# Deformable convolution on one Trainium2 core: offsets loaded earlier in the sync queue, and ScalarE's wait for them placed later

## The chip, the cores and the metric

The kernel runs on one core of a Trainium2 chip. The metric is device time in microseconds (us) of one execution. A core has TensorE (PE in the profile, with PEld for its weight loads), VectorE (DVE), ScalarE (ACT), GpSimd (POOL) and SyncE (SP). Here almost every transfer is issued by SP, as one list in a fixed order, and is carried out by the core's 16 DMA engines.

## The reference

All tensors are float32, 8 images of 32 channels, 112x112 pixels. Two blocks follow each other. The second holds the change:

```python
x = x + L0_conv(_gn(x), ...)      # 3x3 conv, 1x1 conv, batch norm, clip
x = x + L1_conv(_gn(x), ...)      # deformable convolution, below

offset = conv2d(x, w_off, b_off, STRIDE, PAD)       # 18 planes: dy, dx for each of 9 taps
for k in range(K * K):
    ki, kj = divmod(k, K)
    py = base_y[None, :, None] + ki * DIL + off[:, k, 0]
    px = base_x[None, None, :] + kj * DIL + off[:, k, 1]
    samples.append(bilinear_sample(x_t, py, px))    # four neighbours, weighted
out = jnp.einsum('kbhwc,ock->bohw', jnp.stack(samples), weight.reshape(O, C, K * K))
```

## The kernel before, in words

128 partitions hold 4 images x 32 channels, so the 8 images are two groups. The first block and the convolution that makes the offsets take the time up to about 660 us. The rest is the sampling loop, and there the change lies.

The loop has 29 units (DU), each of 8 output rows. A unit has two halves in x, so there are 58 steps t = 2*unit + h. For every step a small dense matrix, the hats, says how each sample is mixed from its neighbourhood. The work of one unit passes over all engines:

- SP loads the unit's offsets from DRAM to o_back, two buffers (load_offsets, line 498: four DMAs).
- ACT makes from them the parts relu(-d), |d| and relu(d) (reach, line 810: three passes for each half, so six for a unit; the wait in front of them is wait_reach, line 817). It does so three units ahead: work_ahead(unit), line 887, works on unit and interleaves the six passes for unit+3 with it.
- POOL completes and multiplies them to weights for four images (complement, line 707; weigh, line 714), two units ahead (ahead, line 740).
- SP stores the weights to DRAM (store_weights, line 507: two DMAs for each image) and reads them back in another layout, a half at a time, to the tile rows (load_rows, line 519: four DMAs). There is one rows tile, so next_rows(t), line 532, waits until PE has placed the rows of step t and then loads those of t+1. weights_stored, line 527, waits until all of a unit's weights have landed in DRAM.
- PE runs, for each step (step and prepare, lines 1406 to 1440): sample(0), sample(1), sample(2) (line 1369), turn (line 1348), and then three times place_hats (line 1355) and convolve_samples (line 1381). place_hats(0) needs the rows. sample(2) needs sample(0) copied out of PSUM.
- ACT and DVE each copy half of what PE leaves in PSUM (copy_samples, copy_hats, copy_turned; on ACT lines 829 to 843).

In program order ACT's work(unit) (line 881) is, for each half: three copy_samples, then lay(t+1), which is copy_turned and three times copy_hats(j), each followed by more(j). work_ahead passes the reach pass as more.

What SP does for a unit stands in serve(unit, a, more, g), line 559. The order is written out by hand: weights_stored(unit+1); next_rows(2*unit+1), which loads the rows of step 2*unit+2; load_x1; load_strip; store_weights(unit+2) for two images; next_rows(2*unit+2), which loads the rows of step 2*unit+3; store_weights(unit+2) for the other two images; the wait for the finished output (summed); store_out; and, in units 0 to 24, a wait until the passes over unit+2 are done (reach_ready) and load_offsets(unit+4). Every wait holds back everything behind it in this list. The offsets of units 0 to 3 are loaded ahead of the loop, those of unit 3 on line 604.

Of the kernel before, what the change touches and what calls it, by code (L numbers as in the profile page):

```python
# [49 lines left out]
NJ = 3  # L50
# [9 lines left out]
HALVES = -(-(W + LY) // (LX * NW))  # L60
# [73 lines left out]
def some(view, start, *dims):  # L134

    first = view[:, start:]
    return bass.AP(tensor=first.tensor, offset=first.offset, ap=[first.ap[0], *([step, n] for step, n in dims)])


def build(nc, x, wbin, w1x1, params, woff, wdef, ident, spread, place,  # L140
          inside, diag, select, pixel, firsts, from_end, out):
    with ExitStack() as ctx:
        def sb(name, shape, dt=F32):
            return ctx.enter_context(nc.sbuf_tensor(name, shape, dt))

        def sem(name):
            return ctx.enter_context(nc.semaphore(name))
# [43 lines left out]
        reach = sb("reach", [UP, UNITS, BX])  # L191
# [47 lines left out]
        reaches = [mixing[0:OBACK, 0:NJ * 2 * IB * BOTH].rearrange("p (j a n) -> p j a n", j=NJ, a=2), reached[:]]  # L239
# [65 lines left out]
        reach_ready = sem("reach_ready")  # L305
# [14 lines left out]
        waits_over = sem("waits_over")  # L320
# [105 lines left out]
        def _(sp):  # L426
# [67 lines left out]
            def load_strip(unit, a):  # L494
                src = g1_dram[:, bass.ds(unit * RU * PITCH, STRIP)]
                sp.dma_start(strips[:, a, :], src).then_inc(strip_landed[a], 16)

            def load_offsets(unit, a):
                src = l_dram[0:1, bass.ds(unit * RU * OROW, RU * OROW)]
                for q in range(2):  # L500
                    for ly in range(LY):
                        own, first = (q * LY + ly) * NPAIR * TAPS, (q * NPAIR * LY + ly) * TAPS
                        sp.dma_start(o_back[own:own + NPAIR * TAPS, a, 0:OBLK], bass.AP(  # L503
                            tensor=src.tensor, offset=src.offset + first * OBLK,
                            ap=[[LY * OROW, NPAIR], [OBLK, TAPS], [1, OBLK]])).then_inc(offsets_in[a], 16)

            def store_weights(unit, images_of):
                own = w_dram[bass.ds(unit * HALVES, HALVES), :, :, :]
                for b in images_of:
                    sp.wait_ge(weight_ready, IB * unit + b + 1)  # L510
                    sp.sem_inc(waits_over, 1)
                    for h in range(HALVES):
                        sp.dma_start(own[h, b, :, :].rearrange("j (p n) -> p j n", n=PART),  # L513
                                     weight[:, b, :, :, h * PART:(h + 1) * PART].rearrange(
                                         "p y x n -> p (y x) n")).then_inc(weight_stored[b], 16)
# [11 lines left out]
            def weights_stored(unit):  # L527
                for stored in weight_stored:
                    sp.wait_ge(stored, 16 * HALVES * (unit + 1))
                    sp.sem_inc(waits_over, 1)  # L530

            def next_rows(t):
                sp.wait_ge(place_done, JOBS * (t + 1))
                sp.sem_inc(waits_over, 1)
                load_rows(t + 1)

            def load_x1(unit, a):
                for h in range(2):
                    sp.dma_start(x1_back[h * 2 * C:(h + 1) * 2 * C, a, :].rearrange("p (q n) -> p q n", q=IP),
                                 x1_pairs[:, :, bass.ds((unit * RU + h * HALF) * PITCH, HALF * PITCH)]).then_inc(  # L540
                                     x1_landed[a], 16)

            def store_out(unit, a, g=None):

                for h in range(2):
                    pair = unit * QUADS + 2 * h - 1
                    src = out_sb[h * 2 * C:(h + 1) * 2 * C, a, :].rearrange("p (q n) -> p q n", q=IP)
                    if g is not None:
                        own, skip, n = g, 0, 2
                    else:  # L550
                        good = [p for p in (pair, pair + 1) if 0 <= p < G * NR and p % NR < NR - 1]
                        if not good:
                            sp.sem_inc(out_stored[a], 16)
                            continue
                        own, skip, n = good[0] // NR, good[0] - pair, len(good)
                    dst = out_pairs[:, own * IP:(own + 1) * IP, bass.ds((pair + skip - own * NR) * LY * W, n * LY * W)]
                    sp.dma_start(dst, src[:, :, skip * LY * W:(skip + n) * LY * W]).then_inc(out_stored[a], 16)  # L557

            def serve(unit, a, more, g=None):
                if more >= 1:  # L560
                    weights_stored(unit + 1)
                    next_rows(HALVES * unit + 1)
                    load_x1(unit + 1, 1 - a)
                if more >= 2:
                    sp.wait_ge(window_ready, 2 * HALVES * (unit + 1))
                    sp.sem_inc(waits_over, 1)
                    load_strip(unit + 2, a)
                    store_weights(unit + 2, range(IP))
                if more >= 1:
                    next_rows(HALVES * unit + 2)  # L570
                else:
                    sp.wait_ge(place_done, JOBS * HALVES * DU)
                    sp.sem_inc(rows_landed, 64)
                if more >= 2:
                    store_weights(unit + 2, range(IP, IB))
                sp.wait_ge(summed, HALVES * (unit + 1) + 1)
                sp.sem_inc(waits_over, 1)
                store_out(unit, a, g)
                if more >= 4:
                    sp.wait_ge(reach_ready, HALVES * NJ * (unit + 3))  # L580
                    sp.sem_inc(waits_over, 1)
                    load_offsets(unit + 4, a)

            sp.wait_ge(x1_ready, BUFS + G * NCH)
            sp.wait_ge(g1_stored[0], 16)
# [23 lines left out]
            for unit in range(2):  # L609
                serve(unit, unit, DU)  # L610
            with sp.Fori(0, (middle_unit - 2) // 2) as j:
                for a in range(2):
                    serve(2 * j + a + 2, a, DU, 0)
            for unit in range(middle_unit, middle_unit + 2):
                serve(unit, unit % 2, DU)
# [138 lines left out]
        def _(act):  # L754
# [55 lines left out]
            def reach(unit, a, reached, h, j):  # L810
                kind, scale = ((ACT.Relu, -1.0), (ACT.Abs, 1.0), (ACT.Relu, 1.0))[j]
                src = some(o_back[:, a, :], h * HALF_W, (OPITCH, 2 * IB), (1, LX), (LX, NW))
                dst = some(reached.rearrange("p j a n -> p (j a n)"), j * 2 * IB * BOTH + h * PART,
                           (BOTH, 2 * IB), (NW, LX), (1, NW))
                nc.scalar.activation(dst, src, kind, scale=scale).then_inc(reach_ready, 1)  # L815

            def wait_reach(unit, a, weighed):
                act.wait_ge(offsets_in[a], 64 * (unit // 2 + 1))
                if not isinstance(weighed, int) or weighed > 0:
                    act.wait_ge(weight_ready, IB * weighed)  # L820
                act.sem_inc(waits_over, 1)
# [7 lines left out]
            def copy_samples(t, i):  # L829
                act.wait_ge(samp_done, NS * t + i + 1)  # L830
                src, dst = samples_of(i, 0)
                nc.scalar.copy(dst, src).then_inc(samp_act, 1)  # L832
# [42 lines left out]
            def lay(t, more=lambda j: None):  # L875
                copy_turned(t)
                for j in range(JOBS):
                    copy_hats(t, j)
                    more(j)

            def work(unit, a, more=lambda h, j: None):
                for h in range(HALVES):
                    for i in range(NS):
                        copy_samples(HALVES * unit + h, i)
                    lay(HALVES * unit + h + 1, lambda j: more(h, j))

            def work_ahead(unit, a):
                wait_reach(unit + 3, 1 - a, unit + 2)
                work(unit, a, lambda h, j: reach(unit + 3, 1 - a, reaches[1 - a], h, j))

            act.wait_ge(g1_stored[1], 16)
            lay(0)
            act.wait_ge(conv_done, BUFS + 2 * G * NCH)
            reach_of(2, 0, reaches[0], 0)
            in_pairs(act, 0, DU - 3, work_ahead)
            for unit in range(DU - 3, DU):
                work(unit, unit % 2)
# [657 lines left out]
```

## Time and profile before

| what | value |
|---|---|
| three runs | 1947.69, 1944.44, 1931.9 us; median 1944.44 |
| the profiled execution | 1940.74 us |
| its span, from the first to the last instruction | 1938.9 us |
| busy share of the span | PE 69%, DVE 48%, POOL 35%, ACT 30% |
| mean granted clock of TensorE | 0.835 of full |
| moved by DMA | 201.73 MB, mean 104 GB/s |

A busy share is a mean over stages that have different limits, so the table says little on the loop by itself. The rows further down come from views of the trace: groups of instructions, one tile's instructions with who waited for them, instructions in order of time, and busy time by stretch. A line such as "17.42 <-DMA o_back<-l_scratch" in square brackets is the idle time of that engine before the instruction, and what ended it. Lines L... are those of the kernel.

### The profile page before, as it was taken

To read this page: it belongs to the slowest core of one execution; us is meant where nothing else is said; L and a number is where in the kernel's file an instruction comes from. 1 tells how busy PE (TensorE), PEld (TensorE's weight loads), DVE (VectorE), ACT (ScalarE), POOL (GpSimd) and SP (SyncE) were. 2 spreads that over 40 slices of the span, in tenths; PEclk is the share of its full clock that TensorE was granted. 3 is DMA by queue.
4 is the path that set the end of the run, shared out by engine and by line. 5 is a ranking of instruction groups with operands and counts; after the bars stand their busy time and mean duration, and the time that the engine had idled before them with its cause. 6 is when DMAs were issued, how large, how long until landed. Compare 5 with 4: busy or idle time off the path is not lost.

```text
span 1938.9 us, 71586 instructions
## 1 busy us (share of the span) xinstructions
PE 1335.5 (69%) x30612; PEld 818.6 (42%) x30613; DVE 922.7 (48%) x1215; ACT 580.6 (30%) x755; POOL 681.8 (35%) x510
## 2 busy tenths in 40 slices
PE   1999992499699756666655666666555666666952
PEld 1554551133233344454444444455444444444731
DVE  5566545766344334444433334444333344444772
ACT  1000002221101234444333334444333344434422
POOL 3554540464286123333222223333222233333300
PEclk9999996799799777887777777788777777878985
DMA  9600004555525644455554444455454444545610
GB/s 255 237 0 0 0 0 143 178 165 163 204 56 151 162 101 89 96 119 98 103 99 100 91 90 88 93 119 109 99 103 92 90 88 90 116 99 106 133 30 7
DMA packets 227595, 201.73 MB, mean 104 GB/s; under 512 B 182804, under 2 KB 202350, under 8 KB 227314
## 3 DMA queue, kind: packets, MB, share of 16 engines
q1 hardware_dynamic: 226450, 186.93, 42.2%
q10 hardware_dynamic: 528, 13.70, 1.7%
q0 software_dynamic: 592, 0.83, 0.2%
q8 instruction: 8, 0.13, 0.0%
q14 instruction: 17, 0.14, 0.0%
HBM read 101.90 MB, written 99.52 MB: 104 GB/s over the span
## 4 chain that ended last, share of the span: by engine, by line
PE 49%; DMA 21%; SPq 18%; issue 5%; DVE 4%; ACT 2%; ACTq 1%; DVEq 0%; POOL 0%; POOLq 0%
PE ps L1326 24%; PE ps L1388 9%; PE ps L1366 9%; DMA images<-w_scratch 8%; DMA o_back<-l_scratch 8%; SPq L513 8%; SPq L523 3%; PE ps L1378 3%; PE ps L1351 3%; SPq L503 3%; SPq L557 2%; DMA early<-in_x 1%; DMA l_scratch<-mixing 1%; ACT images L832 1%; DMA images<-in_x 1%
## 5 line engine op out<-in xcount | busy, mean ns | idle before, releaser
L1326 PE MATMUL ps<-mixing,kernels 128*128 128x448 f32 (+1 forms) x1344 | 520.8, 551 | 118.6 <-POOL mixing L680 113.2
L1378 PE MATMUL ps<-images,early 32*32 32x108 f32 x18560 | 284.3, 278 | 398.6 <-ACT images L832 380.6
L1378 PEld LDWEIGHTS ps<-images,early 32*32 32x32 f32 x18560 | 235.5, 107 | 453.5 <-issue 441.9
L1326 PEld LDWEIGHTS ps<-mixing,kernels 128*128 128x128 f32 (+1 forms) x1344 | 227.7, 170 | 410.5 <-issue 282.9
L1155 DVE COPY images<-ps 128x648 f32<-128x648 f32 x174 | 158.0, 908 | 487.1 <-PE ps L1378 482.6
L680 POOL TENSOR_TENSOR mixing<-images 128x560 f32 (+1 forms) x224 | 274.0, 1255 | 302.4 <-PE ps L1326 131.6
L703 POOL COPY windows<-strips 128x640 f32<-128x640 f32 x116 | 81.7, 736 | 819.3 <-PE ps L1351 812.4
L832 ACT COPY images<-ps 128x648 f32<-128x648 f32 x174 | 131.1, 769 | 559.1 <-DMA o_back<-l_scratch 439.9
L1388 PE MATMUL ps<-images,w 64*64 64x224 f32 x4176 | 257.2, 379 | 0.0
L1160 DVE COPY images<-ps 128x720 f32<-128x720 f32 x177 | 160.7, 908 | 133.9 <-PE ps L1366 133.2
L1388 PEld LDWEIGHTS ps<-images,w 64*64 64x64 f32 x4176 | 149.6, 140 | 83.8 <-issue 51.7
L1366 PE MATMUL ps<-images,place_sb 18*64 18x180 f32 x5664 | 174.3, 359 | 12.8 <-DMA images<-w_scratch 10.4
L782 ACT ACTIVATE early<-ps,chan 128x448 f32<-128x448 f32 (+1 forms) x56 | 35.4, 632 | 474.8 <-PE ps L1326 456.6
L983 DVE TENSOR_TENSOR early<-early,ps 128x448 f32<-128x448 f32 (+1 forms) x112 | 64.4, 615 | 233.0 <-PE ps L1326 233.0
L837 ACT COPY images<-ps 128x720 f32<-128x720 f32 x177 | 144.2, 815 | 101.4 <-PE ps L1366 100.9
L721 POOL TENSOR_TENSOR images<-reached 72x1080 f32<-72x1080 f32 x60 | 148.7, 2496 | 13.6 <-DMA w_scratch<-images 10.2
L721 POOL TENSOR_TENSOR images<-mixing 72x1080 f32<-72x1080 f32 x56 | 138.7, 2496 | 3.7 <-POOL mixing L710 3.7
L1366 PEld LDWEIGHTS ps<-images,place_sb 18*64 18x64 f32 x5664 | 107.8, 146 | 73.7 <-issue 71.9
L947 DVE BATCH_NORM_STATS2 stats<-images (+1 forms) x168 | 95.7, 618 | 30.4 <-DMA images<-in_x 17.3
L1351 PE MATMUL ps<-ident_sb,windows 128*128 128x128 f32 x590 | 101.7, 335 | 2.7 <-DVE mixing L989 2.5
L815 ACT ACTIVATE reached<-o_back 72x480 f32<-72x480 f32 x90 | 97.4, 1093 | 2.2 <-DMA o_back<-l_scratch 2.2
L1351 PEld LDWEIGHTS ps<-ident_sb,windows 128*128 128x128 f32 x590 | 85.5, 175 | 18.1 <-issue 18.1
(103 smaller groups left out, 748.9 us busy)
## 6 DMA issues: line engine op xcount, KB each, us to landing
w_scratch<-images SPq DMA_DIRECT2D x232, 151.9 KB
images<-w_scratch SPq DMA_DIRECT2D x232, 151.9 KB
strips<-g_scratch SPq DMA_DIRECT2D x29, 581.0 KB, 7.2
kernels<-x_scratch SPq DMA_DIRECT2D x58, 232.0 KB, 6.5
x_scratch<-images SPq DMA_DIRECT2D x28, 464.0 KB, 2.8
images<-in_x SPq DMA_DIRECT2D x8, 1568.0 KB, 15.1
early<-in_x SPq DMA_DIRECT2D x28, 448.0 KB, 3.7
out<-mixing SPq DMA_DIRECT2D x55, 224.0 KB, 3.9
```

Of the source, the lines that this page charges most:

```text
L513: sp.dma_start(own[h, b, :, :].rearrange("j (p n) -> p j n", n=PART), weight[:, b, :, :, h * PART:(h + 1) * PART].rearrange("p y x n -> p ...
L680: nc.gpsimd.tensor_tensor(mixed[:, a, i, :].rearrange("p (r x) -> p r x", r=LINES), lines(images, g, n, one), lines(images, g, n, other), ...
L721: nc.gpsimd.tensor_tensor(weight[:, b, :, :, :], some(flat, (IB + b) * BOTH, (0, NJ), (step, NJ), (1, BOTH)), some(flat, b * BOTH, (step, ...
L832: nc.scalar.copy(dst, src).then_inc(samp_act, 1)
L837: nc.scalar.copy(dst, src).then_inc(hats_act, 1)
L1155: nc.vector.tensor_copy(dst, src).then_inc(samp_dve, 1)
L1160: nc.vector.tensor_copy(dst, src).then_inc(hats_dve, 1)
L1326: mm = pe.matmul(conv_ps[a][0:m, i, :], kernel, mixed[:, a, i, ky * W // 2:ky * W // 2 + HALFC], start=(ky == 0), stop=(ky == 2))
L1351: mm = pe.transpose(ps[:, 4 + w // 4, w % 4 * P:(w % 4 + 1) * P], windows[:, w, :, :].rearrange("p g q -> p (g q)"), ident_sb[:])
L1366: mm = pe.matmul(dst, place_sb[r, lx, :], moving, start=True, stop=True)
L1378: mm = pe.matmul(dst, turned[q, w, c], hats[q, at:at + SLOTS], start=True, stop=True)
L1388: mm = pe.matmul(ps[c, 6 + q, 0:acc_n], w3[r, k, :], some(sampled[r, :], k * LINE + (half * HALF + ky) * PART + kx, (PART, HALF), (1, HALF ...
```

## The change

SP issues load_offsets(unit+4), with the wait in front of it, directly behind next_rows(2*unit+2), ahead of the second store_weights, the wait for summed, and store_out. ACT's wait_reach for unit+3 moves from the start of work_ahead to the place right in front of the first of the six passes, behind copy_samples of the first half, copy_turned and copy_hats(0).

```diff
@@ serve(unit, a, more, g)
                 else:
                     sp.wait_ge(place_done, JOBS * HALVES * DU)
                     sp.sem_inc(rows_landed, 64)
+                if more >= 4:
+                    sp.wait_ge(reach_ready, HALVES * NJ * (unit + 3))
+                    sp.sem_inc(waits_over, 1)
+                    load_offsets(unit + 4, a)
                 if more >= 2:
                     store_weights(unit + 2, range(IP, IB))
                 sp.wait_ge(summed, HALVES * (unit + 1) + 1)
                 sp.sem_inc(waits_over, 1)
                 store_out(unit, a, g)
-                if more >= 4:
-                    sp.wait_ge(reach_ready, HALVES * NJ * (unit + 3))
-                    sp.sem_inc(waits_over, 1)
-                    load_offsets(unit + 4, a)
@@ ScalarE
             def work_ahead(unit, a):
-                wait_reach(unit + 3, 1 - a, unit + 2)
-                work(unit, a, lambda h, j: reach(unit + 3, 1 - a, reaches[1 - a], h, j))
+                def ahead(h, j):
+                    if h == 0 and j == 0:
+                        wait_reach(unit + 3, 1 - a, unit + 2)
+                    reach(unit + 3, 1 - a, reaches[1 - a], h, j)
+
+                work(unit, a, ahead)
```

## Rows read from the trace of the kernel before

**Rows 1.** The page: the chain that ended last, share of the span by engine

```profile
PE 49%; DMA 21%; SPq 18%; issue 5%; DVE 4%; ACT 2%; ACTq 1%; DVEq 0%; POOL 0%; POOLq 0%
```

**Rows 2.** One tile, o_back: who waited for it (us, times)

```profile
  ACT images L832: 439.9, 26
```

**Rows 3.** In order of time, from unit to unit: start, us, engine, line, operation, idle before

```profile
1226.06 1.75 SPq L523 DMA_DIRECT2D images<-w_scratch  x4
...
1236.82 3.27 SPq L503 DMA_DIRECT2D o_back<-l_scratch  x4
1245.08 1.49 ACT L832 COPY images<-ps 128x648 f32<-128x648 f32 x2 [17.42 <-DMA o_back<-l_scratch]
...
1245.92 1.96 PE L1378 MATMUL ps<-images,early 32*32 32x108 f32 x96 [15.17 <-ACT images L832]
...
1250.14 1.51 PE L1366 MATMUL ps<-images,place_sb 18*64 18x180 f32 x32
...
1257.95 1.77 SPq L523 DMA_DIRECT2D images<-w_scratch  x4
```

**Rows 4.** SP in order of time: loads of rows, first and last of 25 units

```profile
707.65 1.38 SPq L523 DMA_DIRECT2D images<-w_scratch  x4
...
735.73 1.39 SPq L523 DMA_DIRECT2D images<-w_scratch  x4
...
748.20 1.38 SPq L523 DMA_DIRECT2D images<-w_scratch  x4
...
1733.87 1.41 SPq L523 DMA_DIRECT2D images<-w_scratch  x4
...
1746.58 1.39 SPq L523 DMA_DIRECT2D images<-w_scratch  x4
...
1776.55 1.39 SPq L523 DMA_DIRECT2D images<-w_scratch  x4
```

**Rows 5.** SP in order of time, unit 25, the first without a load of offsets

```profile
1789.17 1.38 SPq L523 DMA_DIRECT2D images<-w_scratch  x4
...
1802.25 1.39 SPq L523 DMA_DIRECT2D images<-w_scratch  x4
...
1814.99 1.38 SPq L523 DMA_DIRECT2D images<-w_scratch  x4
```

**Rows 6.** PE in order of time: the first placements of those two halves

```profile
1797.01 0.87 PE L1366 MATMUL ps<-images,place_sb 18*64 18x180 f32 x32 [0.27 <-DMA images<-w_scratch]
...
1809.76 0.87 PE L1366 MATMUL ps<-images,place_sb 18*64 18x180 f32 x32 [0.50 <-DMA images<-w_scratch]
```

**Rows 7.** SP's waits, 1795 to 1804 us: us in total, times, longest

```profile
SPq L530 <- DMA w_scratch<-images: 2.5, 1, 2.5
SPq L534 <- PE ps L1366: 0.2, 1, 0.2
```

**Rows 8.** Busy time by stretch; last three columns: granted clock, DMA share, GB/s

```profile
1233.00:1234.00 1.00, 0.00 (x0) 0.00 (x0) 0.00 (x0) 0.00 (x0) 0.00 (x0) 1.00 0.74 121
...
1235.00:1236.00 1.00, 0.00 (x0) 0.00 (x0) 0.00 (x0) 0.00 (x0) 0.00 (x0) 0.53 0.90 141
...
1241.00:1242.00 1.00, 0.00 (x0) 0.00 (x0) 0.00 (x0) 0.00 (x0) 0.00 (x0) 0.50 0.13 52
```

**Rows 9.** DMA issues of the loop: times, KB each

```profile
o_back<-l_scratch SPq DMA_DIRECT2D x80, 65.2 KB
```

**Rows 10.** Start of the loop by stretch: rows loaded directly behind offsets (issued 676.0, 673.2)

```profile
686.00:687.00 1.00, 1.00 (x77) 0.83 (x52) 0.00 (x0) 0.31 (x1) 0.00 (x0) 0.50 0.15 38
687.00:688.00 1.00, 1.00 (x35) 0.68 (x29) 0.33 (x1) 0.33 (x1) 0.00 (x0) 0.50 0.02 9
```

**Rows 11.** The chain, start of the loop and unit of rows 3: start, us, what

```profile
675.24 9.29 DMA o_back<-l_scratch
...
689.88 0.80 PE ps L1366 x32
...
1239.46 5.34 DMA o_back<-l_scratch
```

## The prediction

> **What bounds the kernel now.** I read the page's chain of work first: PE has only 49% of it, DMA 21% and SP's queue 18% [rows 1]. So the core often waits for a transfer and for the list that issues it, and PE, busy 69% of the span, is no bound. The second view is the tile o_back with who waited for it: ACT, at its copy of samples (L832), 26 times and 439.9 us, 16.9 us each [rows 2]. There is one such wait ahead of each of units 0 to 25, the units that run work_ahead.
>
> The third view is one unit in order of time [rows 3]. ACT stands at the head of its unit for 17.42 us, though the samples that it should copy are there, and PE's next sample waits 15.17 us for that copy. The offsets come late because SP issues them last in a unit: the rows at 1226.06, then weights and output, the offsets at 1236.82; ACT goes on at 1245.08. I cut a unit at SP's loads of rows. **Half A** runs from the load at 1226.06 to the one at 1257.95, 31.89 us, and holds the stall. **Half B** is the rest, up to the next unit's half A, and has none.
>
> From the load at 707.65 to the one at 1776.55 there are 25 halves A and 24 halves B, 1068.9 us [rows 4]. The first half B is 735.73 to 748.20 = 12.47, the last 1733.87 to 1746.58 = 12.71; the 24 make 302.1 us. The halves A then make 766.8, 30.67 each.
>
> **What takes its place on the PE side.** What a unit is without the stall is shown by unit 25, which loads no offsets, and the unit behind it, ahead of which ACT waits for none: half A is 1789.17 to 1802.25 = 13.08 us, half B 1802.25 to 1814.99 = 12.74 [rows 5]. PE places rows at 1797.01 and again at 1809.76, with waits of at most 0.5 us in front [rows 6]. So 13.08 is what the removed stall alone would leave.
>
> **The SP side.** The edit adds and drops no instruction. Four DMAs and one wait move in front of four weight stores (with two waits for POOL), the wait for summed, and two output stores. The moved wait asks for the passes over unit+2, which ACT ended one unit earlier, and from which the weights already stored in this serve were made; I cost it at nothing. If it were not met, all of that list would slip with it. The output leaves some 3 us later; add_up, which needs its buffer, comes a unit later. Issue time stays: from 1226.06 to the end of the offsets' issue at 1240.09 it is 14.03 us [rows 3]. With some 0.5 us of waits and register work ahead of the next load, SP alone needs 14.5 us for a half A.
>
> **The DMA side decides.** In unit 25 SP stands 2.5 us in weights_stored, and only 0.2 us after it for PE [rows 7]. The landing of the weights is therefore already as late as PE: about 12.85 us behind the load of rows. Whatever goes in front of those weights delays them, and the next load of rows, by the time for which it holds the engines that they use. While offsets move alone, the DMA share is 0.13 of 16, which is two engines, at 52 GB/s; with weights alone it is 0.74, which is twelve [rows 8]. A set of offsets is 4 x 65.2 KB [rows 9], at 52 GB/s 5.0 us; with its start I take 5.2 us on two engines.
>
> Do the weights need those two? The start of the loop has a load that was put behind offsets [rows 10]. Rows were issued at 676.0, directly behind the offsets. The offsets landed at 684.5 [rows 11]; the share is still 0.15 from 686 to 687, and 0.02 after it. So a part of the rows, on two engines, waited until the offsets were through. I read it as one line for each engine, served in order. Rows thus use the offsets' engines. That weights do too is my inference: they use twelve of sixteen and leave only four.
>
> The Trainium skill has a rule on this ("DMA: Bandwidth & Descriptors", section "Why a DMA increments its semaphore by 16 and not by 1"): a transfer issued from this queue is cut over the largest number of engines, at most 16, that divides the slowest dimension of both sides, and takes the lowest-numbered ones. By that, offsets sit on engines 0 and 1, which weights and rows use as well, and the half A of the next paragraph follows; by the shares alone they could sit on engines that weights leave free, and half A would be rival 1's. The rows at the start of the loop agree with the rule, for rows at least.
>
> **The sum.** New half A = 13.08 + 5.2 = 18.3 us. The added term is at least 14.5 - 13.08 = 1.4 us (SP's issue; less is excluded, since SP must issue the four DMAs within it). It is at most 5.2 + 3.95 = 9.2 us: at the loop's start, beside a load of rows, the offsets took 9.29 us to land, and in the loop, almost alone, 5.34 [rows 11]. I take 5.2, since in the new order they run when the rows are in, beside weights on other engines, which is nearer to the case alone.
>
> Saved: 25 x (30.67 - 18.3) = 309 us. Half B goes from 12.57 to the 12.74 of unit 25, where the queue is as full as it will be: 24 x 0.17 = 4 us lost. Unit 0 gains little, for its offsets are not moved: the rows behind them end at 687 [rows 10], and PE places them at 689.88 now [rows 11], so about 2 us. The sum is 307 us off 1940.74, that is **1634 us**. The profiled execution lies 3.7 us under the median of the runs, so I give 1635.
>
> **ACT's new wait.** Count from the start of half A. Rows are in at 7.84 us (1789.17 to 1797.01) [rows 5, 6]; copy_hats(0) is done near 9.7. Offsets follow the rows for 5.2 us and land at about 13, so ACT waits some 3 us. Behind it stand one pass and copy_hats(1), which PE needs for its third placement. That ends at about 16 instead of 13, ahead of the weights at 18.1, so it costs nothing under that cover; without the cover half A would be 16. PE then samples and turns until about 23, and its rows come at 18.3 + 7.5 = 25.8.
>
> **The rivals.**
> (1) The move is free: offsets are hidden, and half A ends with SP's issue at 14.5 us. Saved 25 x 16.17 = 404, with the small terms 402: 1538 us. For it: weights leave four engines free [rows 8]. Against it: the rows' wait behind offsets [rows 10] and a queue whose landing SP already waits for [rows 7]. The Trainium skill speaks for this outcome ("DMA: Bandwidth & Descriptors", section "Rules for kernel authors"): issue a DMA early, wait for it late, and its cost lies beside compute. Here the trace agrees in so far as the late issue stalls ACT for 16.9 us. Chance 0.13.
> (2) Offsets beside other transfers take the long time of the loop's start: half A 13.08 + 9.2 = 22.3, saved 209 - 2: 1734 us. For it: 9.29 us once [rows 11]. Against it: that was beside a load of rows. Chance 0.10.
> (3) TensorE's clock falls in the new gaps, as it does in the stall (0.53 of full in 1235 to 1236, when PE had been idle since 1245.92 - 15.17 = 1230.75) [rows 3, 8]; a placement then takes 1.51 us for 0.87 [rows 3, 6]. From first placement to the next load of rows that makes 1257.95 - 1250.14 = 7.81 us, against 1814.99 - 1809.76 = 5.23. On 24 halves B it costs 2.58 us each: 1635 + 62 = 1697. Against it: PE's gap of 2.8 us, where it is 15 now. Chance 0.10.
> (4) Slower than before: the two engines fall so far behind that weights land later than the stall ended. The place is weights_stored; it decides from 30.67 - 13.08 = 17.6 us of offsets on them in each half A. The longest seen is 9.29. At 20 us it would be 1941 + 60 = 2001. Chance 0.03.
> (5) The change does nothing, since ACT stands as long at its new place: offsets issued 8 us earlier would have to land no earlier. 1941 us; chance 0.02.
>
> **How the numbers follow.** The forecast of 1635 has 0.62. For the range I take half A between 15.3 and 21.5: 1635 - 75 = 1560 and 1635 + 80 = 1715. That leaves out (1), (4), (5) and the far end of (2), about 2 in 10. A measurement of this kernel can tell about 1% from no change; faster by more than that 0.95, within it 0.02, slower 0.03.
>
> **What would show it.** Right: ACT's wait for o_back at L832 gone, and one of some 3 us in front of the passes (L815); SP waiting at L530 in every unit of the loop; loads of rows 18.3 and 12.7 us apart by turns; a clock of 1.0 in most of the loop. Wrong: a half A near 14.5 (rival 1) or above 21; SP waiting at L534, for PE, in place of L530, which would put ACT's new wait or the clock on the path (rival 3); or a wait at L815 of the old length (rival 5).

## The result, and the profile after

The changed kernel takes 1612.59 us (median of 4 runs, 1611.43 to 1613.07), the kernel before on the same chip 1940.72 (4 runs, 1931.9 to 1947.69): 328 us less, a ratio of 0.831 (95% interval 0.8273 to 0.8348). The profiled execution has a span of 1611.1 us and a mean granted clock of 0.916, where that of before had 1938.9 and 0.835. The forecast was 1635, with a range of 1560 to 1715.

The changed kernel is some lines longer, so PE's and DVE's lines have moved by four: its sample is now L1382, the turn L1355, the placement L1370, the convolution L1392. Lines of SP and ACT are as before.

The page's chain that ended last, by engine, against [rows 1]. The transfers' share has grown only because the span is shorter: 21% of 1938.9 us and 25% of 1611.1 are both some 400 us. What has left the chain is mostly PE's part, some 210 us, and SP's, some 75.

```profile
PE 46%; DMA 25%; SPq 17%; issue 6%; DVE 4%; ACT 1%; POOL 1%; ACTq 1%; DVEq 0%; POOLq 0%
```

The tile o_back, what its readers waited for, and who waited for it (us, times), against [rows 2]: the wait at L832 is gone. What is left stands in front of the passes, 61.4 us in 22 waits, 2.8 us each. Four more in the same place are put down to POOL.

```profile
  DMA o_back<-l_scratch: 61.4, 22
  POOL images L721: 11.7, 4
...
  ACT reached L815: 32.3, 11
  ACT mixing L815: 29.1, 11
```

One unit in order of time, against [rows 3]: start, us, engine, line, operation, idle before.

```profile
1027.95 1.77 SPq L523 DMA_DIRECT2D images<-w_scratch  x4
...
1040.69 1.75 SPq L523 DMA_DIRECT2D images<-w_scratch  x4
1042.80 3.25 SPq L503 DMA_DIRECT2D o_back<-l_scratch  x4
1046.39 6.76 SPq L513 DMA_DIRECT2D w_scratch<-images  x4
...
1053.22 1.07 ACT L815 ACTIVATE reached<-o_back 72x480 f32<-72x480 f32 x1 [2.87 <-DMA o_back<-l_scratch]
...
1055.12 1.09 PE L1370 MATMUL ps<-images,place_sb 18*64 18x180 f32 x32 [2.29 <-ACT images L837]
...
1057.64 1.77 SPq L523 DMA_DIRECT2D images<-w_scratch  x4
```

Half B is 1040.69 - 1027.95 = 12.74 us here, half A 1057.64 - 1040.69 = 16.95. Over the 25 halves A and 24 halves B (cut as in [rows 4]) the means are 17.32 and 12.73, where before had 30.67 and 12.59. That closes the account: 25 x 13.35 - 24 x 0.14 = 330 us, and the two spans differ by 327.8. Over these halves (709 to 1448 us) the granted clock is 0.95 in the mean, where before had 0.79 (708 to 1776).

What SP waits for between 740 and 1400 us, some 22 units: us in total, times, longest. Both stand once in each unit: the wait for weights (35.1 / 22 = 1.6 us) at the end of half A, the one for PE (1.2 us) at the end of half B, where the chain goes through PE's third placement. In unit 25 of before SP stood 2.5 us for weights and then 0.2 us for PE, which came last there [rows 7].

```profile
SPq L530 <- DMA w_scratch<-images: 35.1, 22, 2.0
SPq L534 <- PE ps L1370: 26.2, 22, 4.2
```

The chain at the end of the half A shown above: start, us, what. The weights' third store took SP 3.07 us to issue, where the second took 0.35; then the weights land at 1057.21 and the rows are issued next. PE's third placement had ended at 1056.21, so PE was done only 1 us before the weights.

```profile
1046.92 0.35 SPq L513
...
1047.60 3.07 SPq L513
1050.85 6.36 DMA w_scratch<-images
...
1057.30 0.06 SPq L533
```

Busy time by stretch in that half A; the last three columns are granted clock, DMA share and GB/s. At the end of that third store's issue (1047.60 + 3.07 = 1050.67) the share is 0.13 at 52 GB/s, which is what offsets alone gave in [rows 8], worth two engines of 16. The offsets are in when ACT goes on at 1053.22; from 1055 on, with weights and output moving, the share is above 0.9. In the last row PE runs at half its clock, after its own gap of 2.29 us.

```profile
1050.00:1051.00 1.00, 1.00 (x32) 0.62 (x32) 1.00 (x2) 0.35 (x1) 1.00 (x2) 1.00 0.13 52
...
1055.00:1056.00 1.00, 0.88 (x32) 0.57 (x32) 0.00 (x0) 0.95 (x1) 1.00 (x1) 0.82 0.98 206
1056.00:1057.00 1.00, 1.00 (x20) 0.61 (x16) 0.74 (x1) 0.74 (x2) 0.34 (x1) 0.50 0.91 236
```

### The profile page after: what moved, and what is told of

Same layout as the page of the kernel before. It is cut to its first block, busy times and chain, and to the rows that moved or that the text cites. A ratio compares the mean times of both kernels' runs of the same rounds, so it can differ in the third digit from the quotient of the medians.

```text
span 1611.1 us, 71586 instructions
## 1 busy us (share of the span) xinstructions
PE 1298.0 (81%) x30612; PEld 796.9 (49%) x30613; DVE 925.7 (57%) x1215; ACT 580.9 (36%) x755; POOL 680.6 (42%) x510
## 4 chain that ended last, share of the span: by engine, by line
PE 46%; DMA 25%; SPq 17%; issue 6%; DVE 4%; ACT 1%; POOL 1%; ACTq 1%; DVEq 0%; POOLq 0%
PE ps L1330 29%; DMA images<-w_scratch 9%; DMA w_scratch<-images 8%; SPq L513 7%; PE ps L1392 6%; PE ps L1370 6%; SPq L503 4%; SPq L523 4%; PE ps L1382 2%; DMA o_back<-l_scratch 2%; DMA early<-in_x 2%; DMA l_scratch<-mixing 1%; DMA images<-in_x 1%; DMA g_scratch<-images 1%; PE ps L1355 1%
## 5 line engine op out<-in xcount | busy, mean ns | idle before, releaser
L1382 PE MATMUL ps<-images,early 32*32 32x108 f32 x18560 | 281.1, 273 | 17.5 <-issue 7.0
L1382 PEld LDWEIGHTS ps<-images,early 32*32 32x32 f32 x18560 | 241.2, 106 | 71.2 <-issue 59.8
L1392 PE MATMUL ps<-images,w 64*64 64x224 f32 x4176 | 257.6, 379 | 0.0
L1370 PE MATMUL ps<-images,place_sb 18*64 18x180 f32 x5664 | 161.9, 337 | 99.2 <-ACT images L837 55.6
L832 ACT COPY images<-ps 128x648 f32<-128x648 f32 x174 | 133.7, 769 | 188.3 <-PE ps L1382 185.8
L1392 PEld LDWEIGHTS ps<-images,w 64*64 64x64 f32 x4176 | 149.6, 139 | 79.3 <-issue 47.8
L1370 PEld LDWEIGHTS ps<-images,place_sb 18*64 18x64 f32 x5664 | 102.2, 136 | 153.0 <-issue 152.9
L721 POOL TENSOR_TENSOR images<-reached 72x1080 f32<-72x1080 f32 x60 | 148.3, 2490 | 14.5 <-DMA w_scratch<-images 11.1
L951 DVE BATCH_NORM_STATS2 stats<-images (+1 forms) x168 | 95.7, 618 | 30.4 <-DMA images<-in_x 17.3
L815 ACT ACTIVATE mixing<-o_back 72x480 f32<-72x480 f32 x84 | 90.7, 1085 | 34.6 <-DMA o_back<-l_scratch 29.1
L1355 PE MATMUL ps<-ident_sb,windows 128*128 128x128 f32 x590 | 76.6, 277 | 5.5 <-issue 2.6
```

Of the source, the lines that this page charges most:

```text
L721: nc.gpsimd.tensor_tensor(weight[:, b, :, :, :], some(flat, (IB + b) * BOTH, (0, NJ), (step, NJ), (1, BOTH)), some(flat, b * BOTH, (step, ...
L1370: mm = pe.matmul(dst, place_sb[r, lx, :], moving, start=True, stop=True)
L1382: mm = pe.matmul(dst, turned[q, w, c], hats[q, at:at + SLOTS], start=True, stop=True)
L1392: mm = pe.matmul(ps[c, 6 + q, 0:acc_n], w3[r, k, :], some(sampled[r, :], k * LINE + (half * HALF + ky) * PART + kx, (PART, HALF), (1, HALF ...
```

## The experiments

The expectations speak of theory Q: bytes on two engines, in front of the weights, set half A. The others are rivals: SP's issue (I), ACT's new wait (W), one part of the change alone being enough (A, S), the clock (C), and what else their texts name.

All means are of 25 halves A and 24 halves B; times are medians, ratios those to the kernel before on the same chip with their 95% intervals. e1, e2, e6 and e10 share runs of the kernel before at 1945.14 us, e3, e5, e8 and e7 others at 1943.41, and the last three some at 1904.34; these three are therefore compared by ratio, or among themselves. There are two runs of each experiment, and four of e7, e11, e12 and e13. The halves are those of the profiled run, which took 1586.24 us in e6, 1587.48 in e7 and 1585.34 in e12.

```
                     half A  half B   us       ratio
before               30.67   12.59   1940.72
the change           17.32   12.73   1612.59  0.831  (0.8273 to 0.8348)
e1_act_only          22.60   13.22   1758.32  0.9049 (0.8984 to 0.9115)
e2_sp_only           24.70   12.55   1797.4   0.925  (0.9175 to 0.9326)
e6_nine_engines      15.15   13.87   1595.53  0.8211 (0.8083 to 0.8339)
e10_spare            16.70   15.00   1656.46  0.8525 (0.8461 to 0.8589)
e3_issue_only        14.34   12.68   1540.84  0.7929 (0.7898 to 0.7961)
e5_no_offsets        14.03   12.60   1528.98  0.7868 (0.7824 to 0.7913)
e8_behind_weights    20.60   13.39   1717.84  0.884  (0.8806 to 0.8874)
e7_pool_issues       13.13   16.05   1574.55  0.8092 (0.8053 to 0.8131)
e12_turn_twice       13.45   15.46   1577.15  0.8268 (0.821 to 0.8327)
e11_pool_eight       13.12   14.14   1539.65  0.8104 (0.803 to 0.8178)
e13_eight_twice      13.38   14.27   1549.55  0.8142 (0.8084 to 0.8199)
```

### One part of the change at a time

e1 takes ScalarE's half of the diff alone: the wait moves behind the first copies, the offsets stay last in SP's list.

```
             def work_ahead(unit, a):
-                wait_reach(unit + 3, 1 - a, unit + 2)
...
+                    if h == 0 and j == 0:
+                        wait_reach(unit + 3, 1 - a, unit + 2)
```

> Only ScalarE's wait is moved; SP loads the offsets last in a unit, as before. Theory Q (two engines: in the changed kernel the loads of rows wait for weights, which stand behind offsets on the two engines that carry these): the weights land as in unit 25, but the offsets land some 18 to 19 us behind the load of rows, ACT waits at its first pass till then, and PE's third placement ends near 22: half A 22, 25 x (22 - 17.3) = 118 us over the changed kernel, about 1730. Rival A (ACT's moved wait alone is what helps, the place in SP's list does not matter): about 1613.

Measured 1758.32 us, half A 22.60. Two waits of e1, 740 to 1400 us: us in total, times, longest. ACT stands 9.3 us (83.9 / 9) in front of its passes, and SP waits for PE behind it; weights are no longer waited for.

```profile
ACT reached L815 <- DMA o_back<-l_scratch: 83.9, 9, 10.3
...
SPq L534 <- PE ps L1370: 177.4, 37, 9.9
```

e2 takes SP's half alone: offsets behind the rows, ScalarE's wait still at the head of its unit.

```
+                if more >= 4:
+                    sp.wait_ge(reach_ready, HALVES * NJ * (unit + 3))
+                    sp.sem_inc(waits_over, 1)
+                    load_offsets(unit + 4, a)
                 if more >= 2:
                     store_weights(unit + 2, range(IP, IB))
...
```

> Only the load of offsets is moved in SP's list; ScalarE waits at the head of its unit, as before. Theory Q: offsets land about 12.7 us behind the load of rows, ACT copies the samples then, and from that copy to the next load of rows it takes 11.2 to 12.9 us (1245.08 to 1257.95 before): half A about 24.5, 1613 + 25 x 7.2 = 1793. Rival S (the place in SP's list is what helps, ACT's wait can stay): about 1613.

Measured 1797.4 us, half A 24.70. The old wait is still there, shortened from 16.9 to 11.5 us:

```profile
ACT images L832 <- DMA o_back<-l_scratch: 207.3, 18, 12.1
```

Neither half gives the whole. Of the 13.35 us saved in a half A, ScalarE's edit alone gives 8.07 and SP's alone 5.97; together these make 14.04, so they very nearly add.

### Where in SP's list

e8 puts the offsets one step further back, behind the weights instead of in front of them.

```
+                if more >= 2:
+                    store_weights(unit + 2, range(IP, IB))
                 if more >= 4:
...
                     load_offsets(unit + 4, a)
-                if more >= 2:
-                    store_weights(unit + 2, range(IP, IB))
```

> SP loads the offsets behind the second store of weights, ahead of the output: the change, one step later in the list. Theory Q: the weights land as in unit 25, at 12.85, but the offsets only near 18, and ACT's wait then sets half A: pass, copy_hats(1) and the third placement end near 21: 1613 + 25 x 3.7 = 1705. Rival L (only the place ahead of the output counts, since ACT has slack): half A 14.5 to 15, about 1550.

Measured 1717.84 us, half A 20.60. The tile o_back in e8: ACT's waits for it are 7.2 us each, where the change has 2.8, and SP waits for PE alone. Behind the weights, offsets cost more through ACT than they cost through the weights when in front.

```profile
  DMA o_back<-l_scratch: 186.3, 26
```

### The bytes, their engines, or the issue

e3 keeps every DMA of the loop and its issue, but each moves 4 numbers of a row instead of all, so the passes work on old offsets beyond those four. The tile's side of the DMA is cut to the same four, and the last two lines are the loop's call.

```
-                            ap=[[LY * OROW, NPAIR], [OBLK, TAPS], [1, OBLK]])).then_inc(offsets_in[a], 16)
+                            ap=[[LY * OROW, NPAIR], [OBLK, TAPS], [1, n]])).then_inc(offsets_in[a], 16)
...
-                    load_offsets(unit + 4, a)
+                    load_offsets(unit + 4, a, 4)
```

> In the loop each of the four DMAs of offsets moves 4 numbers of a row in place of 907; the rest of o_back keeps the offsets of earlier units. The same four DMAs are issued at the same place, with almost no bytes. Theory Q (weights stand behind the bytes of offsets on two engines): half A falls from 17.3 to SP's 14.5; PE then goes ahead of its rows in half B, and where its clock falls in that gap half B takes 15 in place of 12.7: 1543 at full clock in half B, 1600 with the clock down in every one. Rival I (SP's issue time sets half A): half A stays at 17.3, 1613.

Measured 1540.84 us, half A 14.34. SP still waits for weights more than for PE (740 to 1300 us):

```profile
SPq L530 <- DMA w_scratch<-images: 57.2, 35, 2.9
SPq L534 <- PE ps L1370: 22.8, 20, 2.6
```

e5 issues nothing in the loop; the passes of later units use the offsets of units 2 and 3.

```
-                    load_offsets(unit + 4, a)
+                    sp.sem_inc(offsets_in[a], 64)
```

> In the loop no offsets are loaded at all (SP raises the semaphore itself); the passes use the offsets of units 2 and 3 again. The price of the load in its new place, issue and bytes together. Theory Q: half A is that of unit 25, 13.1, half B 12.7: 1613 - 25 x 4.2 = 1508. Against issue_only it prices the issue alone: theory Q 25 x 1.4 = 35 us between the two; rival I some 80 us (3.3 us of issue in each half A).

Measured 1528.98 us. The issue of 100 DMAs thus costs some 11.9 us in all (1540.84 - 1528.98), about what e5's two runs lie apart (1523.47 and 1534.48), and their bytes 71.8 (1612.59, from the first comparison, less 1540.84). Rival I, which asked for some 80 us of issue, is out. But half A came to 14.03, where unit 25 of before had 13.08 [rows 5]: about 1 us that has nothing to do with offsets. Of it, 0.70 us lie ahead of the first placement, which comes 8.54 us after the load of rows, for 7.84 in that unit [rows 5, 6]. And 13.08 is one half of one run: half A of unit 25 took 13.55 us in the changed kernel and 13.61 in e5.

e10 takes away ACT's wait and keeps the bytes: the loop's DMAs go, from the same place in the list and on the same shapes, to a spare tile that nobody reads; the passes use the offsets of units 2 and 3, as in e5.

```
+        spare = sb("spare", [OBACK, 1, OBLK + 1])
+        spare_in = sem("spare_in")
...
-                    load_offsets(unit + 4, a)
+                    sp.wait_ge(spare_in, 64 * (unit + 1))
+                    sp.sem_inc(offsets_in[a], 64)
+                    load_offsets(unit + 4, a, spare, spare_in)
```

> The loop's offsets go to a spare buffer that nobody reads, by the same four DMAs at the same place in SP's list; the passes use the offsets of units 2 and 3 again and wait for no load. So the two engines are as busy as in the changed kernel, and ACT's wait is gone. Theory Q (weights behind offsets): half A stays at 17.3, less at most the 1 us between PE's end and the next load of rows: 1590 to 1613. Rival W (ACT's new wait sets half A): half A falls to SP's 14.5 to 15, about 1550.

Measured 1656.46 us: half A stays, at 16.70, so ACT's wait sets at most 0.6 us of it, and W is out. What was missed is half B, 15.00 for 12.73. Two waits of e10, 740 to 1400 us, then SP and PE in order of time, from one load of rows to the next:

```profile
PE ps L1377 <- DMA images<-w_scratch: 86.6, 34, 4.6
...
SPq L538 <- PE ps L1377: 70.5, 21, 5.5
```

```profile
1017.90 1.77 SPq L527 DMA_DIRECT2D images<-w_scratch  x4
...
1020.39 1.28 PE L1362 MATMUL ps<-ident_sb,windows 128*128 128x128 f32 x10
1025.04 1.24 PE L1377 MATMUL ps<-images,place_sb 18*64 18x180 f32 x32 [3.36 <-DMA images<-w_scratch]
1026.21 2.52 PE L1399 MATMUL ps<-images,w 64*64 64x224 f32 x24
...
1030.80 0.87 PE L1377 MATMUL ps<-images,place_sb 18*64 18x180 f32 x32
...
1031.96 1.75 SPq L527 DMA_DIRECT2D images<-w_scratch  x4
```

PE no longer stops for ACT in half A, so it is through with its turn (1020.39 + 1.28 = 1021.67) 3.4 us before its rows land, and then its convolution takes 2.52 us for 1.37. The pause itself costs nothing: in the 24 halves B, PE places rows 7.25 us after their load is issued, and 7.26 in the changed kernel. What grows is the time from there to the next load, 7.75 us for 5.48, in which PE works in part at half its clock. The low clock was moved from a place where weights hid it to one where nothing does.

e6 spreads the same bytes differently: the source is walked with the nine taps outermost instead of the two pairs. Rows of offsets thereby land in permuted places, so the passes work on offsets of the wrong taps.

```
-                            ap=[[LY * OROW, NPAIR], [OBLK, TAPS], [1, OBLK]])).then_inc(offsets_in[a], 16)
+                            ap=[[OBLK, TAPS], [LY * OROW, NPAIR], [1, OBLK]] if wide else
+                            [[LY * OROW, NPAIR], [OBLK, TAPS], [1, OBLK]])).then_inc(offsets_in[a], 16)
```

> In the loop the source of each load of offsets is walked tap first, then row pair; it lands the rows of offsets on other partitions, so the offsets used are permuted. Same four DMAs, same bytes, same number of packets, but a slowest dimension of 9 in place of 2. Theory Q: spread over nine engines the offsets occupy each for some 1.2 us in place of 5, weights land some 4 us earlier, and half A ends at SP's own 14.5 to 15: 1613 - 25 x 2.5 = 1550. Rival I (SP's issue time sets half A): no change, 1613. Rival W (ACT's new wait sets half A): the wait shrinks too, so also about 1550.

Measured 1595.53 us, half A 15.15: 2.17 us less for the same bytes from the same place. ACT's wait is gone here too; against e10, which has none either, half A is 1.55 us less. The 25 halves A take 14.2 to 16.2 us, those of the change 16.6 to 17.9, so they are told apart; the times of the two kernels, by their ratios, are not. The Trainium skill ("DMA: Bandwidth & Descriptors", section "Why a DMA increments its semaphore by 16 and not by 1") has a transfer from this queue cut over the largest number up to 16 that divides the slowest dimension of both sides. By that, 2 and 18 give two engines, 9 and 18 give nine, and the fall of half A agrees with it; the 52 GB/s of the lone offsets (above) agrees for the two.

Time missed the expectation by 45 us, of which 27 lie in half B, which rose to 13.87 (24 x 1.14); it is about 12.5 us in half of the units, 14 to 17 in the others. PE in order of time in one of the long ones, every line from the turn on:

```profile
783.48 1.28 PE L1356 MATMUL ps<-ident_sb,windows 128*128 128x128 f32 x10
787.00 0.87 PE L1371 MATMUL ps<-images,place_sb 18*64 18x180 f32 x32 [2.24 <-DMA images<-w_scratch]
787.80 1.74 PE L1393 MATMUL ps<-images,w 64*64 64x224 f32 x24
789.47 1.50 PE L1371 MATMUL ps<-images,place_sb 18*64 18x180 f32 x32
790.90 2.52 PE L1393 MATMUL ps<-images,w 64*64 64x224 f32 x24
793.35 1.50 PE L1371 MATMUL ps<-images,place_sb 18*64 18x180 f32 x32
794.78 2.52 PE L1393 MATMUL ps<-images,w 64*64 64x224 f32 x24
```

The same stretch by time (granted clock, DMA share, GB/s last): the clock goes from 1.00 to 0.50 after the pause, and behind the fall each placement with its convolution takes 3.9 us instead of 2.1. As in e10, rows are placed no later than in the change (7.18 us after their load); half B grows behind that, 6.68 us for 5.48.

```profile
786.00:787.00 1.00, 0.00 (x0) 0.03 (x1) 0.00 (x0) 0.00 (x0) 1.00 (x2) 1.00 1.03 238
...
789.00:790.00 1.00, 1.00 (x24) 0.51 (x24) 1.00 (x1) 0.74 (x1) 1.00 (x1) 0.50 0.81 258
```

### Away from SP's list

e7 lets GpSimd issue the offsets, in `ahead`, behind its complement; SP's block goes, and ACT waits on semaphores of their own.

```
-                if more >= 4:
...
-                    load_offsets(unit + 4, a)
...
+            def ahead(unit, a, load=True):
...
+                if load:
+                    load_offsets(unit + 4, a)
...
-            def wait_reach(unit, a, weighed):
-                act.wait_ge(offsets_in[a], 64 * (unit // 2 + 1))
+            def wait_reach(unit, a, weighed, ahead=None):
+                if ahead is None:
+                    act.wait_ge(offsets_in[a], 64 * (unit // 2 + 1))
+                else:
+                    act.wait_ge(offsets_ahead[a], 64 * ahead)
```

> The loop's offsets are loaded by POOL, on its own queue, behind complement (which waits for the same passes), some 20 us ahead of their use; SP's list has no offsets in the loop. Theory Q: the bytes no longer stand in front of the weights in one line, though they share engines; ACT does not wait; half A 13.1 to 15; with half B at 12.7 to 15 (clock) 1510 to 1600, 1540 most likely. Rival E (the two engines have too much to move in any order: about 30 us in a unit): half A and B together stay at 30, 1613.

Measured 1574.55 us (4 runs, 1568.54 to 1587.48), faster than the change. Half A is 13.13, which is what unit 25 has. But half B is 16.05: 12.7 to 15.4 in 11 of the 24, above 16 in 13. A long one:

```profile
744.55 2.66 POOL L742 DMA_DIRECT2D o_back<-l_scratch  x4 [0.83 <-POOL mixing L707]
...
746.90 1.74 SPq L524 DMA_DIRECT2D images<-w_scratch  x4
...
755.96 1.51 PE L1385 MATMUL ps<-images,place_sb 18*64 18x180 f32 x32 [2.24 <-DMA images<-w_scratch]
757.40 2.52 PE L1407 MATMUL ps<-images,w 64*64 64x224 f32 x24
...
763.72 1.50 PE L1385 MATMUL ps<-images,place_sb 18*64 18x180 f32 x32
...
765.52 1.75 SPq L524 DMA_DIRECT2D images<-w_scratch  x4
```

Rows are placed 9.06 us after their issue, and all three placements run at half clock: 18.62 us. GpSimd issues the offsets 10.1 to 11.5 us into half A in each of these units, so ahead of the rows of half B, here by 2.35 us. In the mean half B takes 8.96 us to its first placement and 7.09 from there on, where e5, without offsets, has 7.25 and 5.35: half of the loss is late rows, half is behind them, where the clock is. So the bytes seem to meet the rows now in place of the weights; that this is what makes rows late is argued, not shown. Was it the pause alone? e12 is e7 with the turn of windows done twice, which fills PE's pause with work of no use.

```
-                for w in range(NW):
+                for w in [*range(NW), *range(NW)]:
```

> As pool_issues, but PE runs the ten transposes of turn twice in each step, with the same result: 1.28 us more of PE work ahead of its wait for rows. In pool_issues the halves B stand at 12.7 to 14 or at 18; in a long one PE waits 2.2 us for rows, the granted clock falls to 0.5, and a placement with its convolution takes 3.9 us for 2.1. Theory C (the clock makes the long halves B): the wait shrinks to about 1 us, the clock stays, halves B fall to 13.5, halves A rise by 0 to 0.8: 1575 - 25 x 2 = 1525, faster with more work. Rival P (the late rows themselves make them, the clock only follows): halves B stay at 16 in the mean, and 1.28 us more PE work costs 0 to 0.8 us in each half A: 1575 to 1595.

Measured 1577.15 us, ratio 0.8268 for 0.8092: not better. Long halves B are 8 of 24, where e7 has 13, but e7's profile is of its longest run, so how much of that the second turn does is not shown. The other halves B are some 0.5 us longer and half A 0.3. Rows are placed as late as in e7, at 9.33 us. The clock as priced there (1525 us) does not explain e7.

e11 is e7 with eight DMAs of nine rows in place of four of eighteen.

```
+                        for p in range(NPAIR):
+                            pool.dma_start(o_back[own + p * TAPS:own + (p + 1) * TAPS, a, 0:OBLK], bass.AP(
+                                tensor=src.tensor, offset=src.offset + (first + p * LY * TAPS) * OBLK,
+                                ap=[[OBLK, TAPS], [1, OBLK]])).then_inc(offsets_ahead[a], 16)
...
+                    act.wait_ge(offsets_ahead[a], 128 * ahead)
```

> As pool_issues, but by eight DMAs of nine rows each, which can use nine engines in place of two; same bytes. Theory Q with C: no two engines fall behind, rows of half B are late by 1.2 us at most, and the clock falls in fewer halves B: half A 13.1, half B 13.5 to 15: 1520 to 1560. Rival N (the number of engines does not matter, since the bytes share the same sixteen engines anyway): 1575.

Measured 1539.65 us, against 1577.15 for e12 on the same chip; long halves B are 2 of 24. Against e7 only ratios can be set, 0.8104 and 0.8092, which are not told apart. e13 is both edits.

> Both edits together: POOL's eight DMAs of nine rows and the transposes run twice. Theory Q with C: half A 13.1 to 14, half B 13 with the clock at full: 1510 to 1530. If the clock is not what lengthens half B, no better than pool_eight alone.

Measured 1549.55 us, no better than e11 (1539.65). But against e12 the eight DMAs are the only difference, on the same chip: 1549.55 for 1577.15, ratios 0.8142 and 0.8268, whose intervals do not touch. Half B is 14.27 for 15.46, and rows are placed 8.75 us after their load for 9.33, so with the second turn in both, the smaller DMAs help. PE's waits for rows in e11 and in e13, 740 to 1350 us: the second turn cuts them from 47.7 us to 19.5, and half B does not fall (14.27 for 14.14). It puts its own work where the wait was.

```profile
PE ps L1386 <- DMA images<-w_scratch: 47.7, 42, 2.6
```

```profile
PE ps L1386 <- DMA images<-w_scratch: 19.5, 22, 1.7
```

## Why the prediction came out as it did

**The stall.** Forecast: ACT's 16.9 us at L832 go, and come back as some 3 us in front of the passes. Measured: 2.8 us, and none at L832. It takes both edits (e1, e2).

**PE behind ACT's wait.** Forecast: the third placement ends at about 16 us of half A, under the weights. Measured: 1055.12 + 1.09 - 1040.69 = 15.5, with weights 1 us later. e10, without that wait, has half A at 16.70, so the cover held to within 0.6 us.

**Weights behind offsets.** Forecast: offsets sit on engines that the weights need, SP waits at L530 in each unit, and that sets half A. All three were seen. e3 shows that it is the bytes (17.32 to 14.34), e6 that it matters how they are spread over engines (16.70 in e10 to 15.15), e5 that the issue of the DMAs is small (0.31).

**The size of that term was off.** The forecast added 5.2 us to 13.08; measured, half A is 4.24 above 13.08. This is the one term that misses: 25 x (18.3 - 17.32) = 24.5 us, and the forecast lies 22.4 above the time. Its make-up was also not the forecast's. 13.08 to e5's 14.03 is 0.95, not from offsets; e5 to e3 is 0.31, issue, for which the forecast held at least 1.4; e3 to the change is 2.98, bytes and the wait for them, of which e10 leaves at most 0.62 to the wait. So offsets cost the weights about 2.4 to 3 us, for 5.2 forecast, and an unforeseen 0.95 made up part of the miss: that the time came so near is in part luck, two errors of opposite sign. The forecast charged the whole time that offsets hold two engines, as if these had no idle time in unit 25; that some of the 5.2 falls into such time is argued, not shown. A slip beside it: 1634 us and the 3.7 us by which the profiled execution lies under the median make 1638, not 1635.

**Half B.** Forecast 12.74, measured 12.73, which is 0.14 above before, where the forecast charged 0.17. The agreement is luck. 23 of the 24 halves B have 12.61 us in the mean, hardly more than before (12.59), and a single one of 15.70, in which two placements ran at half clock, makes up the rest; the forecast's 0.17 stood for a fuller queue in every unit.

**The rivals.** (1), the free move, is out, with half A 17.3 for 14.5; e3 reaches its 1538 (1540.84) only by taking the bytes away. The Trainium skill's "Rules for kernel authors" ("DMA: Bandwidth & Descriptors") advise an early issue and a late wait. The trace agrees for ACT (16.9 to 2.8 us); the price of the early issue was paid by the weights behind it in SP's list. (2) is out: offsets held the weights up for less than their own 5.2 us. (3) happened in part: the clock does fall after PE's gap in half A (0.50 in 1056 to 1057), but the slow placement is covered by weights, and of the halves B only that one of 15.70 is longer. In e6, e7 and e10 it is on the path. (4) and (5) are out by the time itself.

**Left open.** Why e5's halves A are longer than that of unit 25. Whether the weights are late because they stand behind offsets on the engines or because SP is held in issuing them (3.07 us in the store above): no run separates the two. Why in e7 the rows of half B come late in some units and not in others, and why eight DMAs are better: with DMAs from GpSimd's queue no view here shows which engines they take. A version from SP's list with nine engines and the rows in their places was not tried.

## What to carry to other kernels

When a load is moved forward in a list of DMAs, ask first on how many engines it runs and what stands behind it: a transfer on two engines holds up a wide one that needs the same two, and its price is what the followers lose (here 2.4 to 3 us), not its own time (some 5 us alone). Then ask where the pause goes that the move leaves: here a pause of 2.3 us under the landing of weights was free, and one in front of rows cost 1.1 us (e6) or 2.3 us (e10) of each half B in the mean, not by the wait but by the lower clock behind it. If a queue is full of work that sets the end, another queue is worth a run: with GpSimd issuing the offsets the kernel takes 1575 us (e7), and 0.81 of before either way (e7, e11).

## What the runs showed of the hardware

Offsets on two engines lengthen SP's issue of what follows them. The line of the weights' stores in the changed kernel, then in e6 and in e3: times, and ns of one, least, median and most. The median is 1547 ns with two engines, 490 with the spread of e6 and 521 with hardly any bytes. Before, it was 806, and single stores of 4.5 us are found there too, so a long store is not new; it has become the rule.

```profile
L513 SPq DMA_DIRECT2D w_scratch<-images x232: 312/1547/4652, 602.8 to 1491.7; - x116
```

```profile
L514 SPq DMA_DIRECT2D w_scratch<-images x232: 313/490/4460, 602.1 to 1465.0; - x116
```

```profile
L513 SPq DMA_DIRECT2D w_scratch<-images x232: 312/521/4687, 602.7 to 1421.2; - x116
```

Taking waits away lowered the clock where it mattered. e10 and e6 remove ACT's wait, so PE runs into one longer wait for the rows of half B (2.9 to 4.9 us in e10, 1.1 to 2.8 in e6, at most 2.3 in the change); the granted clock then goes to 0.50, of the two levels the one of 1.2 GHz, in every half B of e10 and in 12 of 24 in e6, and a placement takes 1.50 us for 0.87. The pause's length alone does not decide: in e6 one of 2.76 us was not followed by a fall and one of 1.60 was. e10 took 44 us more than the change although it waits for less.
